# Routed experts: results scattered to four places per token instead of gathered

**Profiler page.** One profiled execution on the slowest core, in us unless ns is written; L12 is line 12 of the kernel. 1 busy time (PEld: TensorE's weight loads), 2 busy tenths in 40 slices (PEclk: granted clock), 3 DMA queues, 4 the chain that ended last, 5 costly groups with the idle time before them and its releaser, 6 DMA issues. The chain is left out here.

```text
span 5042.3 us, 84846 instructions
## 1 busy us (share of the span) xinstructions
PE 3187.7 (63%) x23336; PEld 1940.3 (38%) x23336; DVE 3597.4 (71%) x13747; ACT 2179.0 (43%) x3929; POOL 1564.5 (31%) x1367
## 2 busy tenths in 40 slices
PE   4777779988887999877776665555555554113200
PEld 1222234446663444356664444433333343112100
DVE  7999966657885656588886887888888887662232
ACT  5999943325553444344443333444444443001100
POOL 5777720000002222300003223111111113773477
PEclk9999989999998999998898997556655655556655
DMA  2000000000000000000000000000000002001222
GB/s 59 4 4 4 4 16 0 0 5 7 6 7 19 1 0 0 7 11 9 9 9 4 0 0 7 3 3 3 3 3 3 3 3 93 26 1 39 68 65 62
DMA packets 108578, 71.74 MB, mean 14 GB/s; under 512 B 63562, under 2 KB 101467, under 8 KB 107516
## 3 DMA queue, kind: packets, MB, share of 16 engines
q1 hardware_dynamic: 92028, 48.92, 3.8%
q0 software_dynamic: 16384, 21.10, 1.6%
HBM read 53.08 MB, written 29.36 MB: 16 GB/s over the span
## 5 line engine op out<-in xcount | busy, mean ns | idle before, releaser
L366 PE MATMUL PS<-IDENT,a_T 128*77 128x128 f32 (+1 forms) x3584 | 626.3, 324 | 20.2 <-ACT a_xw L455 15.0
L929 ACT ACTIVATE l_H<-l_H 128x2048 f32<-128x2048 f32 (+2 forms) x256 | 597.5, 2710 | 2.9 <-POOL l_H L981 2.7
L366 PEld LDWEIGHTS PS<-IDENT,a_T 128*77 128x77 f32 (+1 forms) x3584 | 539.4, 184 | 58.4 <-issue 33.1
L981 POOL TENSOR_TENSOR l_H<-l_feat,l_text 128x4096 f32<-128x4096 f32 x64 | 450.4, 7039 | 131.3 <-PE PS L885 130.6
L474 ACT ACTIVATE a_Pr<-PS 77x512 f32<-77x512 f32 (+1 forms) x640 | 376.7, 591 | 144.7 <-PE PS L366 140.3
L885 PE MATMUL PS<-l_H,l_wide 128*32 128x512 f32 (+1 forms) x2560 | 332.4, 595 | 163.7 <-ACT l_H L929 163.7
L552 POOL TENSOR_TENSOR a_T<-a_mx,a_T 128x616 f32<-128x616 f32 x128 | 155.4, 1215 | 900.0 <-DVE a_mx L632 899.9
L1003 DVE TENSOR_TENSOR l_H<-PS,l_text 128x2048 f32<-128x2048 f32 (+1 forms) x192 | 411.9, 2147 | 2.1 <-ACT l_text L956 2.1
L404 PE MATMUL PS<-a_Wo,a_OT 128*128 128x128 f32 x384 | 111.2, 379 | 417.2 <-DVE a_vaug L704 307.7
L460 ACT ACTIVATE a_yT<-PS 128x128 f32<-128x128 f32 x192 | 53.2, 277 | 683.1 <-PE PS L321 683.1
L541 POOL TENSOR_TENSOR X<-X,a_bo 128x128 f32 (+1 forms) x192 | 87.3, 455 | 825.5 <-DVE a_y L589 825.5
(11 more groups left out here) (280 smaller groups left out, 8145.4 us busy)
## 6 DMA issues: line engine op xcount, KB each, us to landing
a_cT<-in_ctxT SPq DMA_DIRECT2D x128, 38.5 KB, 1.8
X<-in_x SPq DMA_DIRECT2D x8, 512.0 KB, 7.2
expert_rows<-e3r_zero SPq DMA_DIRECT2D x4, 1024.0 KB, 7.0
e_w<-in_L_ffn_w SPq DMA_DIRECT2D x1, 4096.0 KB
expert_rows<-e3r_y,e3r_rows_at POOLq DMA_INDIRECT x256, 2.1
e3x_xin<-expert_rows SPq DMA_DIRECT2D x32, 128.0 KB, 2.2
expert_results<-e3x_res SPq DMA_DIRECT2D x32, 128.0 KB, 1.8
e3c_yk<-expert_results,e3c_at POOLq DMA_INDIRECT x256, 2.5
```

The lines of the kernel that those rows point to most:

```text
L366: last = pe.transpose(PS[0:keys, 4 + g % 2, j * S:(j + 1) * S], T[:, u, c:c + keys], m.IDENT[:, :])
L929: act.activation(cells, cells, ACT.Tanh).then_inc(q[f"tanh{part}"], 1)
L981: pool.tensor_tensor(H[:, a, lo * S:hi * S].rearrange("p (t f) -> p t f", f=S), bcast(feat[:, a, :], 1, hi - lo), bcast(text[:, a, lo:hi], ...
```

**Starting point.**

| what | value |
|---|---|
| median of three runs | 5055.49 us |
| profiled execution, its own time | 5044.09 us |
| its span in the profile | 5042.3 us |
| instructions | 84846 |
| busy PE, DVE, ACT, POOL | 63%, 71%, 43%, 31% |
| DMA engines, mean busy share from 2.5% to 80% of the span | 0 tenths in each slice |
| DMA engines in the last four slices | 1, 2, 2, 2 tenths |

**Computes.**

```python
probs_all = softmax(x @ router_w)            # 8192 tokens, 64 experts
top_p, top_i = top_k(probs_all, 4)
...
buf = zeros((E, 128, h)).at[expert_id, pos].set(perm_x)   # pos over 127 is dropped
h1 = einsum('ech,ehf->ecf', buf, w1)
y = einsum('eci,eih->ech', silu(h1[..., :64]) * h1[..., 64:], w2)
perm_y = y[expert_id, pos]                                # pos over 127 reads row 127
out = zeros((T, h)).at[token_idx].add(perm_y * perm_probs[:, None])
```

**Modification.** Routing now works on a row of 200 values (128 features, 64 probabilities, four keys, one token code, padding) in four buffers, runs two groups ahead, and scatters the whole row; VectorE no longer picks weights. Choices past the slots become a matrix `wfT` of weights. In the expert stage VectorE finds from keys and code at which of 32768 places (four per token) each slot's result belongs, scales it, and GpSimd scatters it there with two indirect DMAs per pair. The last row of each expert is kept, and the combine loads four contiguous places per token, sums them, and adds x and the product of `wfT` with the last rows. Both tables are cleared during layer 0. Loops are unrolled by four.

```diff
@@ layer0_experts
+            pool.memset(zero[:, :], 0.0).then_inc(m.s_zero, 1)
+        @block.sync
+        def _(sp):
+            clear_rows(sp, m, zero)

+def clear_rows(sp, m, zero):
+    width = zero.shape[1]
+    sp.wait_ge(m.s_zero, 1)
+    n = 0
+    for table in (m.rows, m.shares):
+        flat = table.rearrange("(p a) d -> p (a d)", p=128)
+        for c in range(0, flat.shape[1], width):
+            part = min(width, flat.shape[1] - c)
+            sp.dma_start(flat[:, c:c + part], zero[:, 0:part]).then_inc(m.s_cleared, 16)
+            n += 16
+    m.cleared = n
+    sp.wait_ge(m.s_cleared, n)

+def run_fours(eng, step, lead, tail, n):
+    last = n // 4 * 4 - 4
+    for s in range(-lead, 4):
+        step(s, s % 4, s // 4)
+    with eng.Fori(0, last // 4 - 1) as j:
+        c = eng.snap(j + 1)
+        s0 = eng.snap(4 * c)
+        for v in range(4):
+            step(s0 + v, v, c)
+    for s in range(last, n + tail):
+        step(s, s % 4, s // 4)
@@ routing, GpSimd
                                 pool.indirect_dma_start(
-                                    out=rows[:, :],
+                                    out=m.rows[:, :],
...
-                                    in_=y[:, u, g * D:(g + 1) * D], in_offset=None,
+                                    in_=row4(v)[:, g, :], in_offset=None,
@@ routing, VectorE
-                                c = g * K + k
-                                last = dve.scalar_tensor_tensor(
-                                    out=junk[:, u, c * E:(c + 1) * E], in0=key[:, u, g * E:(g + 1) * E],
...
+                        dve.tensor_copy(row4(v)[:, :, KEYS:KEYS + K], s3)
+                        dve.tensor_copy(row4(v)[:, :, CODE:CODE + 1], code[:, bass.ds(i * G, G)].unsqueeze(2))
...
+                        if past(s, 2):
+                            dve.wait_ge(q[f"scat{u}"], (2 * c + v // 2) * (G * K * 16))
+                        if real(s + 2, NG):
+                            normalise(s + 2, (v + 2) % 4)
+                        if real(s + 1, NG):
+                            less_max(s + 1, a)
                         if real(s, NG):
-                            less_max(s, u)
-                            select(s, u)
-                            place(s, u)
+                            place(s, u, v)
                         if real(s + 1, NG):
-                            normalise(s + 1, a, h + u)
+                            select(s + 1, a, (v + 1) % 4)
@@ experts, SyncE: loads of 2 x 128 rows of 800 bytes into four buffers, no stores; at the end
+                sp.dma_start(m.lasts.rearrange("(a e) d -> a (e d)", a=1), stage[CAP - 1:CAP, :, :]
+                             .rearrange("p n c -> p (n c)")).then_inc(q["last"], 16)
+                sp.wait_ge(q["last"], 16)
+                for half in range(2):
+                    sp.dma_start(lastT[half * E:(half + 1) * E, :], m.lasts[:, :]).then_inc(q["lastin"], 16)
@@ experts, GpSimd
+                    pool.wait_ge(q["ress"], q.nth("ress", s))
+                    for e in range(2):
+                        pool.indirect_dma_start(
+                            out=m.shares[:, :],
+                            out_offset=bass.IndirectOffsetOnAxis(ap=share_at[:, v, e:e + 1], axis=0),
+                            in_=res[:, u, e * D:(e + 1) * D], in_offset=None,
+                            bounds_check=PLACES - 1, oob_is_err=False).then_inc(q[f"sent{u}"], 16)
@@ experts, VectorE
+                    for e in range(2):
+                        last = dve.scalar_tensor_tensor(
+                            out=which[:, u, e * K:(e + 1) * K], in0=x3[:, e, KEYS:KEYS + K],
+                            scalar=own[:, bass.ds(2 * i + e, 1)], in1=rank[:, :], op0=ALU.is_equal, op1=ALU.mult,
+                            accum_out=place_k[:, u, e:e + 1])
...
+                def step(s, v, c):
                     if real(s + 1, NP):
+                        find_places(s + 1, a, (v + 1) % 4, c + (v + 1) // 4)
                         dve.wait_ge(q["gate"], q.nth("gate", s + 1))
...
-                            dve.wait_ge(q[f"store{u}"], h * 16)
-                        dve.tensor_copy(res[:, u, :], PS[:, 4 + u, 0:2 * D]).then_inc(q["ress"], 1)
+                            dve.wait_ge(q[f"sent{u}"], (2 * c + v // 2) * 32)
+                        dve.wait_ge(q["meta"], q.nth("meta", s))
+                        for e in range(2):
+                            dve.tensor_scalar(res[:, u, e * D:(e + 1) * D], PS[:, 4 + u, e * D:(e + 1) * D],
+                                              xin[:, v, bass.ds(2 * s + (e * (ROW + 1) + D), 1)], None, ALU.mult)
+                        dve.tensor_copy(stage[96:CAP, bass.ds(s, 1), :].rearrange("p n c -> p (n c)"),
+                                        PS[96:CAP, 4 + u, 0:2 * D]).then_inc(q["ress"], 1)
@@ combine
-                        pool.indirect_dma_start(
-                            out=yk[:, u, k * D:(k + 1) * D], out_offset=None, in_=results[:, :],
...
+                    sp.dma_start(four[:, v, :], m.shares[bass.ds(s * (S * K), S * K), :]
+                                 .rearrange("(t k) d -> t (k d)", k=K)).then_inc(q[f"c{v}"], 16)
+                    pe.matmul(PS[:, s % 4, 0:D], wfT[half, s // 2 * S:(s // 2 + 1) * S], lastT[half, :],
+                              start=True, stop=True) \
+                        .then_inc(q["far"], 1)
+                        dve.tensor_tensor(base[:, v, :], PS[:, v, 0:D], seq(m.X, s), ALU.add).then_inc(q["base"], 1)
+                        dve.wait_ge(q[f"c{v}"], c * 16 + 16)
+                        dve.tensor_reduce(sums[:, v, :], four[:, v, :].rearrange("p (k d) -> p d k", d=D), AX, ALU.add) \
+                            .then_inc(q["four"], 1)
+                        dve.tensor_tensor(done[:, w, :], base[:, w, :], sums[:, w, :], ALU.add).then_inc(q["sum"], 1)
+                    act.dma_start(t["out"][bass.ds(s, 1), :, :].rearrange("b s d -> (b s) d"), done[:, v, :]) \
+                        .then_inc(q[f"out{v}"], 16)
```

More of the change, by code:

```diff
@@ L1703, in _ @@
             run_slots(dve, step, 2, 1, NG)
+def run_fours(eng, step, lead, tail, n):
[9 more added lines that the diff above has]
+        step(s, s % 4, s // 4)
+ROW = 200
+CAPACITY, CHOSEN = 128, 4
+SLOTS = 64 * CAPACITY
+PLACES = B * S * CHOSEN
+def clear_rows(sp, m, zero):
[10 more added lines that the diff above has]
+    sp.wait_ge(m.s_cleared, n)
 def layer3_experts(nc, m, t):
     n = "L3_ffn_"
-    E, K, CAP, I = 64, 4, 128, 64
-    SLOTS = E * CAP
+    E, K, CAP, I = 64, CHOSEN, CAPACITY, 64
     NP = E // 2
+    KEYS, CODE = D + E, D + E + K
     with ExitStack() as ctx:
@@ L1722, in sb @@
             return ctx.enter_context(nc.sbuf_tensor(f"e3_{name}", shape, dt))
-        rows = nc.dram_tensor("expert_rows", (SLOTS, D), F32, kind="Internal").ap()
-        results = nc.dram_tensor("expert_results", (SLOTS, D), F32, kind="Internal").ap()
         w1, w2 = sb("w1", [D, E, 2 * I]), sb("w2", [2 * I, NP, D])
-        results_at = sb("results_at", [S, B, K], U32)
-        weight = sb("weight", [S, B, K])
+        wfT = sb("wfT", [2 * E, B // 2 * S])
+        lastT = sb("last", [2 * E, D])
         q = Signals(ctx, nc, "e3", [
[L1730 to L1734, removed]
+            "consts", "centred", "y", "yTps", "yT", "logits", "lmax", "lt", "exp", "lsum",
+            "lrec", "prob", "top", "topk", "marked", "mask", "red", "ahead", "pos", "near", "over", "key", "skey",
+            "skeytop", "at", "wf", "wfTps", "wfT", "passed", "held", "scat0", "scat1", "in0", "in1", "in2", "in3", "xT", "xTs",
+            "up", "gate", "hid", "hidT", "hidTs", "down", "rank", "coded", "meta", "ress", "sent0", "sent1",
+            "last", "lastin", "far", "c0", "c1", "c2", "c3", "four", "base", "sum", "out0", "out1", "out2", "out3",
+            "loaded"])
         PS = m.PS
@@ L1803, in front @@
                         for g in range(G):
-                            last = pe.transpose(PS[:, 6, g * S:(g + 1) * S], y[:, u, g * D:(g + 1) * D], m.IDENT[:, :])
+                            last = pe.transpose(PS[:, 6, g * S:(g + 1) * S], row4(v)[:, g, 0:D], m.IDENT[:, :])
                         last.then_inc(q["yTps"], 1)
@@ L1820, in positions @@
                             pe.wait_ge(q["ahead"], q.nth("ahead", i, 1))
-                        if past(i, 1):
-                            pe.wait_ge(q["far"], q.nth("far", i, 1))
+                            pe.wait_ge(q["over"], q.nth("over", i, 1))
                         for g in range(G):
@@ L1832, in positions, with turn_far @@
                         last.then_inc(q["pos"], 1)
-                    def step(s, u, h):
-                        a = (u + 1) % 2
+                    def turn_far(i, u):
+                        pe.wait_ge(q["wf"], q.nth("wf", i))
+                        if past(i, 1):
+                            pe.wait_ge(q["wfT"], q.nth("wfT", i, 1))
+                        for g in range(G // 2):
```

(225 more changed lines are left out.)

107 lines of the change are left out of this document (52 added, 55 removed).

**Estimate beforehand.** GpSimd's indirect transfers were taken to pace routing and the old combine. From 5055 us, 220 (combine) and 5 (routing) were subtracted and 20 (experts) added: 4850 us, range 4815 to 4895.

**After the run.** Change in run time: -4.5%.

| | before | after |
|---|---|---|
| median of eight runs each | 5055.46 us | 4829.13 us |
| span of the profiled execution | 5042.3 us | 4828.4 us |
| routing | 359.6 us | 361.1 us |
| experts, up to the first work of the combine | 109.7 us | 124.2 us |
| combine | 332.2 us | 92.2 us |

The ratio is 0.9553, with a 95% interval of 0.9542 to 0.9563: 226 us less, against a forecast of 205 us less. The stages are cut here at the first or last instruction of each, a little otherwise than in the earlier trace rows. The three stages give 224 us. Of the 10 us ahead of them, 1.8 us are there when the attention behind layer 0 gives its first statistics, and the rest arises later, in code that the change leaves as it was; the profiled execution before was itself 11 us under its median, which fits, so they are not counted as a cost of the change.

The account below looks back on a forecast made before the run.

Parts of the forecast that it names:

- What bounds it: Old combine: GpSimd's 256 gathers are about 320 us of its 338, hidden by nothing; the change removes them all.
- The new combine: Last layer's combine: VectorE step of 1.75 us, 64 of them 112 us, 118 us with start and end; 220 saved.
- Routing: 5 us of gain were expected: Last layer's routing: still 256 scatters, some loop gaps hidden, 5 us saved, part of it paid at the start.
- the deeper pipeline: Routing: was to hide some loop gaps, for 5 us saved.
- a scatter's price does not follow its bytes: Routing: rows growing from 512 to 800 bytes were taken to cost GpSimd nothing.
- the way to slower: Indirect scatters priced by bytes: routing pays 180 us, new scatters 60 more, kernel 5090 us; slower was given 0.04 overall.
- Experts: 20 us of loss were expected: Expert stage: pairs from 3.1 to about 3.5 us lose 12 us, and 8 more are lost outside them.
- constants, the last rows' round trip and the last scatters: Expert stage: these were to cost 8 us beyond the 12 us lost in the pairs.
- VectorE's added work: Expert pairs: about 1.5 us more VectorE work per pair, for finding places, a scaled eviction in halves and a copy.
- Clearing 23 MB in layer 0: Layer 0: clearing 23 MB was to be free, as the profile shows the DMA engines idle there.

**Why the prediction was right, and where a term was off.**

**What bounds it: right.** The prediction said that GpSimd paces the old combine, 256 gathers of 0.95 us and 0.3 us of issue each with nothing to hide them, and that taking them away is nearly the whole gain. This is the main cause of the measured outcome, 5055.46 to 4829.13 us: the combine went from 332.2 to 92.2 us. With four gathers per sequence put back in place of the one contiguous load, and all else as changed, it took 327 us and the kernel 5067.16 us, no faster than before. The Trainium skill's page Perfetto Trace Analysis, section DMA Optimizations, says that spreading DMAs over the issuing engines may help where descriptor generation is the bottleneck. The traces fit it: GpSimd was busy for 243 of 332 us while the DMA engines were busy 0.24 of the time, and with SyncE and ScalarE issuing plain transfers they were busy 0.79; but 64 loads also took the place of 256 gathers, so no run here shows the spreading alone.

**The new combine: mechanism right, size off.** The prediction took its step as the sum of three VectorE durations, 1.1 + 0.3 + 0.3, rounded up to 1.75 us, and the stage as 118 us; it was 92. The durations were nearly right (1.04, 0.31 and 0.31 us, 1.65 in all). The failed step is that they were added: the order of the code lets each operation wait on none of its neighbours, and each starts about 0.1 us before the recorded end of the last, so a step takes 1.34 us. Over 64 steps this overlap is 20 us of the miss of 26, and the other 6 us are the durations and the rounding up (1.75 for 1.65 us). Made to wait for one another, the same operations take 2.03 us a step and the kernel 4871.04 us, 42 more. That VectorE and not the loads paces the stage is read from the trace, where it waits for loads 2.1 us in all. The Trainium skill's page VectorE: DVE Perf Modes, section "The DRAIN you can't avoid", says of chained copies that leaving out semaphores gains nothing, and adds that an operation which is not held starts earlier. The trace agrees with the second, by the 0.1 us above. The first does not hold for the chain here, where making each operation wait for the one ahead of it costs 0.69 us per three operations; no run here has chained copies.

**Routing: 5 us of gain were expected, 1.5 us were lost.** The prediction held that the deeper pipeline hides gaps between scatters. The 256 scatters took 333.7 us from the first start to the last before and 334.3 after. In both traces a scatter is followed by a gap of 0.30 us, and two longer gaps of about 1.65 us stand ahead of the same two scatters, the 114th and the 226th, so the deeper pipeline took none of them away; their cause is not shown. A third less VectorE work and two groups of lead are worth nothing where GpSimd waited for VectorE's addresses only 1.5 us in all before (0.6 after). That a scatter's price does not follow its bytes was right: 993 ns at 512 bytes, 995 at 800. Most rows of the later scatters are dropped, but it holds for the first 50 or so as well, with most of their rows landing: 0.99 us each before, where they moved 3.0 MB, and 1.00 us after, where they moved 4.6 MB. With it the way to slower that the prediction named, 5090 us if the price followed the bytes, fell away.

**Experts: 20 us of loss were expected, 14.5 were measured.** The pairs, from first load to last result, went from 102.1 to 107.0 us, 5 more instead of 12; constants, the last rows' round trip and the last scatters took the other 9.5, against 8. The reason given for the pairs, VectorE's added work, was not the limit: VectorE was busy for 67 of the stage's 124 us. It stood idle 29.7 us before it scaled the experts' results; the profile puts 13.7 us of that down to matmuls and names no cause for 15.8. With four buffers in place of two for the scaled results, so that VectorE waits for scatters further back, that idle time fell to 1.1 us and the kernel to 4811.41 us, so the return of a buffer from its scatter was part of the limit. The granted clock of TensorE is another candidate: the same stage, with two buffers, took 124.2 and 125.1 us in traces where it was 0.80 in the mean and 115.1 us in one where it was 0.87, and 106.7 us with four buffers at 0.87. At the same mean clock the buffers are worth 8 us, and the loss against the stage before (109.7 us at 0.85) lay between 5 and 15 us from trace to trace. No run changes the clock alone.

**Clearing 23 MB in layer 0: free**, as said; the next layer began within 2 us of its old place, and that shift was there before the clearing.

Together: routing 1.5 and experts 14.5 us lost, combine 240 us gained, 224 in sum and 226 measured. The size of the experts' loss is that of one trace; what sets the clock that it goes with stays open.

**What to carry to other kernels.**

Count indirect DMAs before bytes: each held GpSimd for about 1.3 us here, its gap of 0.3 us included, whether its rows had 512 or 800 bytes, so a layout in which a few scatters feed contiguous loads beats many gathers. Price a chain of VectorE operations by the distance from start to start, and order it so that neighbours are independent; added durations of 1.65 us stood for a step of 1.34 us with independent neighbours and of 2.03 us with waits. When a slow transfer has to free a double buffer, look at the return of the buffers as well as at the engine's work: two more buffers were worth 8 us at the same granted clock.

**What the runs showed of the hardware.**

Three VectorE operations of 1.04, 0.31 and 0.31 us ran at 1.34 us per round when independent and, at durations of 1.03, 0.29 and 0.29 us, at 2.03 us when each waited for the last by a semaphore. In the combine the DMA engines carried 228 GB/s at a busy share of 0.79, and VectorE waited for the loads 2.1 us in all. The clearing in layer 0 wrote 1 MB transfers while matmuls and VectorE ran, with no change that shows in the length of that layer. An indirect DMA of 128 rows held GpSimd for 0.95 to 1.00 us and was followed by 0.30 us of gap, as a gather or a scatter, at 512 or 800 bytes a row. The changed expert stage took 115.1 us at a mean granted clock of TensorE of 0.87 and 124.2 and 125.1 us at 0.80; that the clock is the cause is not shown.
